# A graph network's edge loop: relus moved to VectorE, single-row fetches in every round of 12 groups

**Profile.** The page is one execution under the profiler, slowest core; times in us unless marked ns, Lnnn a source line. Parts: engine busy times, 40 slices in busy tenths (PEclk is TensorE's granted clock), DMA queues, the critical chain, the costliest instruction groups (busy, mean ns, idle before and its releaser), DMA issues.

```text
span 9353.7 us, 99522 instructions
## 1 busy us (share of the span) xinstructions
PE 4874.0 (52%) x14396; PEld 3048.8 (33%) x14397; DVE 1691.4 (18%) x4182; ACT 990.8 (11%) x1583; POOL 4603.0 (49%) x4920
## 2 busy tenths in 40 slices
PE   5655545555555455554555555554555555545555
PEld 4333333333333233333333333332333333333333
DVE  4111111111111111111111111111111111111111
ACT  3111001000111001010000111110111011101111
POOL 5555545444555354454444455535555454445552
PEclk7555555555555555555555555555555555555555
DMA  3111111111111111111111111111111111111111
GB/s 99 49 44 43 44 41 43 42 40 42 45 43 44 35 42 43 42 43 41 41 42 42 43 43 43 44 38 46 44 44 44 41 44 41 41 42 43 44 45 29
DMA packets 226647, 409.09 MB, mean 44 GB/s; under 512 B 102528, under 2 KB 125443, under 8 KB 225459
## 3 DMA queue, kind: packets, MB, share of 16 engines
q0 software_dynamic: 154464, 316.65, 13.5%
q10 hardware_dynamic: 38032, 69.39, 2.5%
q1 hardware_dynamic: 33579, 18.23, 0.7%
HBM read 378.17 MB, written 25.69 MB: 43 GB/s over the span
## 4 chain that ended last, share of the span: by engine, by line
SPq 61%; issue 37%; DVE 1%; PE 1%; another core or an unknown queue 0%; DMA 0%; ACT 0%; ACTq 0%; DVEq 0%
SPq L336 51%; SPq L333 10%; DVE onehot L790 0%; PE bank L632 0%; DMA out_acc<-x_t 0%; SPq L358 0%; DVE rows L815 0%; SPq L228 0%; PE bank L673 0%; PE bank L623 0%; PE bank L647 0%; PE bank L700 0%; SPq L229 0%; DMA rows<-h_table 0%
## 5 line engine op out<-in xcount | busy, mean ns | idle before, releaser
L399 POOL DMA_INDIRECT rows<-h_table,idx x4827 | 4565.8, 946 | 4652.2 <-PE bank L673 2327.8
L673 PE MATMUL bank<-onehot,rows 128*128 128x64 f32 x9966 | 2218.7, 400 | 4329.7 <-ACT rows L584 3315.8
L673 PEld LDWEIGHTS bank<-onehot,rows 128*128 128x128 f32 x9966 | 2104.4, 308 | 5717.4 <-ACT rows L584 3808.6
L669 PE MATMUL bank<-edgew,attr 65*128 65x512 f32 x2496 | 2237.3, 1009 | 9.4 <-DMA w2s<-w 9.4
L584 ACT ACTIVATE rows<-rows 128x512 f32<-128x512 f32 x1248 | 782.1, 628 | 8038.8 <-DVE rows L928 4959.6
L928 DVE TENSOR_TENSOR rows<-bank,rows 128x512 f32<-128x512 f32 x1248 | 859.0, 688 | 2586.4 <-DMA rows<-h_table 2544.8
L924 DVE TENSOR_TENSOR agg_t<-bank,agg_t 128x64 f32 x1248 | 278.9, 224 | 4203.5 <-remote 1997.1
L669 PEld LDWEIGHTS bank<-edgew,attr 65*128 65x128 f32 x2496 | 669.0, 312 | 281.7 <-issue 281.7
L914 DVE TENSOR_TENSOR onehot<-bank,dst_rel 128x256 f32<-128x256 f32 x1248 | 518.3, 415 | 203.7 <-issue 203.7
L700 PE MATMUL bank<-hid,w2s 128*128 128x512 f32 x300 | 200.0, 788 | 38.4 <-ACT hid L526 33.6
L692 PE MATMUL bank<-agg_t,w1s 128*128 (+1 forms) x150 | 149.1, 1097 | 1.5 <-DVE agg_t L924 1.5
(11 more groups left out here) (83 smaller groups left out, 484.9 us busy)
## 6 DMA issues: line engine op xcount, KB each, us to landing
rows<-h_table SPq DMA_DIRECT2D x13728, 0.5 KB
rows<-h_table ACTq DMA_DIRECT2D x6240, 0.5 KB
rows<-h_table,idx POOLq DMA_INDIRECT x4827
attr<-ea_t ACTq DMA_DIRECT2D x155, 256.0 KB
h_table<-h_n ACTq DMA_DIRECT2D x48, 256.0 KB
h_table<-rows SPq DMA_DIRECT2D x24, 256.0 KB, 3.0
out<-out_acc ACTq DMA_DIRECT2D x24, 256.0 KB
out_acc<-x_t ACTq DMA_DIRECT2D x4, 1280.0 KB, 16.5
```

The source lines that it names most:

```text
L399: return g.indirect_dma_start(dst, None, h_table[l % 2], bass.IndirectOffsetOnAxis(ap=index, axis=0))
L669: return nc.tensor.matmul(dst[0:EP, 0:tiles * D], cols, edgew[:, l, 0:tiles * D], start=True, stop=True)
L673: last = nc.tensor.matmul(dst[:, 0:WIN], rows[0:EP, slot, j, :], onehot[0:EP, hot_slot, j, :], start=(j == 0), stop=(j == tiles - 1))
```

**Starting point.**

| | value |
| --- | --- |
| time, median of 3 | 9368.3 us |
| profiled execution, its own time | 9355.51 us |
| its span | 9353.7 us |
| PE busy | 4874.0 us (52%) |
| POOL busy | 4603.0 us (49%) |
| DVE busy | 1691.4 us (18%) |
| ACT busy | 990.8 us (11%) |
| single rows by SyncE (L336) | 13728 |
| single rows by ScalarE (L574) | 6240 |
| gathers by GpSimd (L399) | 4827, 946 ns each |
| DVE L928 waiting for rows | 2544.8 us, 84 times |

**Reference program.**

```python
h = x_normalised @ enc_w + enc_b
for l in range(3):
    e = edge_attr @ edge_w[l] + edge_b[l]
    msg = relu(h_list[l][src] + e)                 # gather a row of h for every edge
    agg = segment_sum(msg, dst)                    # edges are sorted by dst
    z = (1 + eps[l]) * h_list[l] + agg
    z = relu(z @ mlp_w1[l] + mlp_b1[l]) @ mlp_w2[l] + mlp_b2[l]
    h_list.append(relu(z))
out = x + concat(h_list) @ out_w + out_b
```

**Change tried.** A round has 12 groups, in two halves of 6, in place of 16 in two halves of 8. 416 groups are 34 rounds and one of 8 groups. In each round the last tile of groups 5 and 11 (5 and 6 in the last round) is fetched by single rows, 68 of each tile by SyncE and 60 by ScalarE, with register loads of 24, 24, 20 and of 32, 28 numbers. ScalarE no longer computes relus in the layers: VectorE adds the rows to the edge terms in PSUM and writes the relu from PSUM to the ring, and does the two relus of the node MLP. ScalarE is left with rows, loads of edge attributes and stores of finished units.

```diff
-HB = 8
-RING = 16
+HALVES = ((0, 6), (6, 6))
+HB = 6
+RING = 12
+SLOTS = 16
-SYNC_GROUP, SHARED_GROUP = 14, 13
-SHARED_BY_SYNC = 48
-CHUNK = 16
-ACT_ROWS = 8
+ROW_GROUPS = (5, 11)
+LAST_ROW_GROUPS = (5, 6)
+BY_SYNC = 68
+CHUNKS = {"sync": (24, 24, 20), "act": (32, 28)}
...
+        def fetch_rows(eng, l, b, u, first, chunks, named):
+            for count in chunks:
+                with ExitStack() as held:
+                    at = [held.enter_context(eng.register(f"row_at{next(named)}")) for _ in range(count)]
+                    eng.load(at, row_at[u:u + 1, bass.ds(b * EP + first, count)])
+                    for i in range(count):
+                        row = rows[first + i:first + i + 1, row_groups(b)[u], TG - 1, :]
+                        eng.dma_start(row.bitcast(u8), table_row(l, eng, at[i])).then_inc(fetched_of(b, u), 16)
+                first += count
...
-                    freed(SHARED_GROUP)
-                    fetch_rows(b, 1, SHARED_GROUP, SHARED_BY_SYNC, shared_fetched)
-                    freed(SYNC_GROUP)
-                    fetch_rows(b, 0, SYNC_GROUP, EP, sync_fetched)
+                    for u, group in enumerate(row_groups(b)):
+                        freed(group)
+                        fetch_rows(sp, l, b, u, 0, CHUNKS["sync"], named)
...
-                with act.Fori(0, NFULL) as b:
-                    edge_body(b, RING)
-                edge_body(NFULL, REST)
+                for u in range(2):
+                    fetch_rows(act, l, 0, u, BY_SYNC, CHUNKS["act"], named)
+                with act.Fori(0, NFULL - 1) as c:
+                    for half, (start, n) in enumerate(HALVES):
+                        wait_apart(act, e_done, c * RING + (l * NG + start + n + S0))
+                        load_attr((c + 1) * RING + start, half, n)
+                        store_unit(c, half)
+                        wait_apart(act, agg_done, c * RING + (l * NG + ROW_GROUPS[half] + 1 + S0))
+                        fetch_rows(act, l, c + 1, half, BY_SYNC, CHUNKS["act"], named)
...
+                def relu_z(i, cols=UC):
+                    n = l * NU + i
+                    for c, ps in enumerate((zh_ps, zt_ps)):
+                        dve.wait_ge(z_done, n * HC + (c + 1 + N0))
+                        v.tensor_scalar(hid[:, c, 0:cols], ps[:, 0:cols], b1s[:, l * HC + c:l * HC + c + 1], 0.0,
+                                        ALU.add, ALU.max).then_inc(hid_ready, 1)
...
-                        add_terms(k, e_ps[k % NE_PS], tiles).then_inc(summed, 1)
-                        if kk == 4 and groups - half * HB >= HB:
+                        part = rows[0:EP, k, 0:tiles, :]
+                        total = e_ps[k % NE_PS][0:EP, 0:tiles * D].rearrange("p (t d) -> p t d", d=D)
+                        v.tensor_tensor(total, total, part, ALU.add).then_inc(summed, 1)
+                        dve.wait_ge(summed, first_group + (k + 1 + S0))
+                        v.tensor_scalar(part, total, 0.0, None, ALU.max).then_inc(relued, 1)
+                        if kk in (2, 3, 4) and in_full:
                             with dve.If(unit > 0):
-                                node_take(unit_before(unit))
+                                (relu_z, relu_h, node_take)[kk - 2](unit_before(unit))
```

More of the change, by code:

```diff
@@ L47, in gnn_kernel @@
     NGP = NTE // TG
-    NB = NGP // HB
-    NBU = NG // HB
+    NB = NGP // RING * 2
+    NBU = NFULL * 2 + sum(REST >= start + n for start, n in HALVES)
     L = w1.shape[0]
@@ L56, in gnn_kernel @@
     assert NT % XP == 0 and FIRST % UT == 0 and FIRST < XP and XP % UT == 0 and HC == 2 and NI > 8
-    assert ND * UT + LAST == -(-nodes // P) and NB == -(-NG // HB) and NGP <= P * GR and NI <= NBU
-    assert REST == RING and EP % CHUNK == 0 and SHARED_BY_SYNC % CHUNK == 0
-    assert (EP - SHARED_BY_SYNC) % ACT_ROWS == 0 and (EP - SHARED_BY_SYNC) // ACT_ROWS < SHARED_GROUP < SYNC_GROUP < RING - 1
+    assert ND * UT + LAST == -(-nodes // P) and NGP == (NFULL + 1) * RING and NGP <= P * GR and NI <= NBU
+    assert sum(CHUNKS["sync"]) == BY_SYNC and sum(CHUNKS["act"]) == EP - BY_SYNC
+    assert HALVES[1][0] < REST and max(LAST_ROW_GROUPS) < REST - 1
     h_table = [nc.dram_tensor(f"h_table{u}", (NR * P, D), f32).ap() for u in range(2)]
@@ L79, in gnn_kernel @@
         agg_t = sb("agg_t", [P, NP + WIN])
-        rows = sb("rows", [P, RING, TG, D])
+        rows = sb("rows", [P, SLOTS, TG, D])
         attr = [sb(f"attr{i}", [KA, HB * EP]) for i in range(2)]
@@ L200, in gnn_kernel @@
         row_at_in = sem("row_at_in")
-        sync_fetched = sem("sync_fetched")
-        shared_fetched = sem("shared_fetched")
+        fetched = sems("fetched", 3)
         e_done = sem("e_done")
@@ L252, in unit_before, with row_groups, fetched_of @@
                 "the table holds 1 to ND or 0, and 0 is branched around"))
+        def row_groups(body):
+            return LAST_ROW_GROUPS if isinstance(body, int) and body == NFULL else ROW_GROUPS
+        def fetched_of(body, u):
+            return fetched[2 if u and row_groups(body) == LAST_ROW_GROUPS else u]
         def real_tiles(body, k):
@@ L260, in uses_of_half, with in_half @@
         def uses_of_half(half):
-            return NFULL + (REST > half * HB)
+            return NFULL + (REST > HALVES[half][0])
+        def in_half(k):
+            half = int(k >= HALVES[1][0])
+            return half, k - HALVES[half][0]
         def load_left(eng):
@@ L285, in _ @@
                 load_x(sp, part)
[L286 to L293, removed]
             for i in range(NI):
@@ L306, in _ @@
                     sp.dma_start(idx[0:EP, :], src_t).then_inc(idx_in, 16)
-                    for u, k in enumerate((SYNC_GROUP, SHARED_GROUP)):
+                    for u, k in enumerate(ROW_GROUPS):
                         of_group = src_g.rearrange("(b t) e -> b t e", t=RING * TG)[:, k * TG + TG - 1, :]
-                        sp.dma_start(row_at[u:u + 1, :].rearrange("a (b e) -> a b e", e=EP), of_group.unsqueeze(0))\
-                          .then_inc(row_at_in, 16)
+                        full = row_at[u:u + 1, 0:NFULL * EP].rearrange("a (b e) -> a b e", e=EP)
+                        sp.dma_start(full, of_group[0:NFULL, :].unsqueeze(0)).then_inc(row_at_in, 16)
+                        tile = (NFULL * RING + LAST_ROW_GROUPS[u]) * TG + TG - 1
+                        sp.dma_start(row_at[u:u + 1, NFULL * EP:], src_g[tile:tile + 1, :]).then_inc(row_at_in, 16)
                 if i == 14:
@@ L314, in _ @@
                     sp.dma_start(b2s[:, :], b2).then_inc(s_par, 16)
+                if i == 18:
+                    sp.wait_ge(s_zeroed, 4)
+                    for half, (start, n) in enumerate(HALVES):
+                        sp.dma_start(attr[half][0:KA - 1, 0:n * EP], ea_t[:, start * EP:(start + n) * EP])\
+                          .then_inc(attr_in[half], 16)
+                if 0 <= i - (NI - TG - 2) < TG:
+                    j = i - (NI - TG - 2)
+                    cols = slice(j * D, (j + 1) * D)
+                    sp.dma_start(edgew[j * KE:(j + 1) * KE, :, cols], edge_w.rearrange("l k n -> k l n"))\
+                      .then_inc(s_edgew, 16)
+                    sp.dma_start(edgew[KA - 1:KA, :, cols], edge_b.rearrange("(a l) n -> a l n", a=1))\
+                      .then_inc(s_edgew, 16)
                 if i == 16:
@@ L327, in far_pass @@
                         sp.dma_start(far_attr[0:KA - 1, :], ea_t[:, bass.ds(g * EP, EP)]).then_inc(f_attr, 16)
[L329 to L336, removed]
                 def fetch_body(b):
@@ L419, in _ @@
                         g.wait_ge(idx_in, 16)
-                    if l == 0 and group == HB:
+                    if l == 0 and group == 8:
                         g.wait_ge(s_ready, 1)
@@ L424, in _ @@
                     tiles = min(TG, NTR - group * TG)
-                    if slot in (SYNC_GROUP, SHARED_GROUP):
+                    if slot in row_groups(group // RING):
                         tiles = TG - 1
@@ L434, in _ @@
         def _(act):
-            for s in (hid_ready, h_ready):
-                act.sem_inc(s, N0)
             act.dma_start(encw[:, :], enc_w).then_inc(s_enc, 16)
@@ L520, in _ @@
                 load_weights(l)
[L522 to L536, removed]
                 def store_out(i):
@@ L552, in store_last @@
                        .then_inc(stored, 16)
[L554 to L594, removed]
@@ L596, in _, with load_attr, store_unit @@
-                act.wait_ge(stored, l * NU * 16 + 16)
-                with act.Fori(0, NFULL) as b:
-                    edge_body(b, RING)
-                edge_body(NFULL, REST)
+                def load_attr(first, half, n):
+                    act.dma_start(attr[half][0:KA - 1, 0:n * EP], ea_t[:, bass.ds(first * EP, n * EP)])\
+                       .then_inc(attr_in[half], 16)
+                def store_unit(b, half):
+                    unit = load_unit(act, b * 2 + half)
+                    with act.If(unit > 0):
```

(87 more changed lines are left out.)

**Forecast.** SyncE's queue was taken to bound the kernel: rows, loads, round end and gather delays, 42.2 + 8.9 + 2.5 + 46 x 0.765 = 88.8 us a round, add 162 us over three layers, giving 9,530 us, range 9,170 to 9,800 us.

**Outcome.** Run time went up by 3.6%.

The kernel after takes 9689.6 us (median of 9 runs, 9673.21 to 9726.29); the kernel before took 9359.8 us on the same chips (10 runs, 9327.15 to 9387.62). The ratio is 1.0362, 95% interval 1.0338 to 1.0386: 3.6% slower, some 330 us, where 162 us had been forecast.

What follows compares the result with a forecast made beforehand.

Steps and rivals of the forecast that it cites:

- ScalarE's doubled rows: ScalarE issues twice as many rows beside SyncE, which may slow both; no size given.
- SyncE's list of single-row transfers: SyncE's queue sets the end: 51.0% of the chain to single-row transfers, 9.7% to loads of their row numbers.
- A load of 24 row numbers: SyncE's register load, by slope from shorter loads: 1.56 us; six loads make 8.9 us of a round of 12 groups.
- the rows of SyncE: SyncE's queue: 136 rows in a round of 12 groups, 42.2 us undisturbed; 184 more rows a layer.
- The end of a round: SyncE's queue at each round's end: about 2.5 us, taken over into the round of 12 groups.
- that part is worth nothing by itself: Relus moving from ScalarE to VectorE: no effect, as neither engine is on the path.
- a fixed price of 0.765 us for each gather: GpSimd's row gathers hold SyncE up: 46 x 0.765 us in a round of 12 groups.
- gathers that disturb less when spread: Way to the faster side: 0.69 us a gather, round 85.3 us, end about 9,170 us; chance of faster 0.27.

**Why the prediction was right on the side and too small in size.**

**The main cause.** The kernel became slower because the edge relu left ScalarE. With that relu given back, and ScalarE's rows issued 12 at a time behind it, the changed kernel took 8,823 us in place of 9,690 us; against a kernel with ScalarE's rows issued in the very same pattern but the relu on VectorE (9,768 us) it is 945 us. VectorE's second pass over each group, which comes with the move, is in these 945 us; in rounds of 16 that pass alone cost 1.2%. All the rest of the change, the rounds of 12 with two tiles split between SyncE and ScalarE and the node relus on VectorE, together with that pattern, is worth 5.9% in the other direction (8,823 us against 9,375 us before on the same chip). The measured +3.6% is a gain that the relu's move more than eats. From the other side, the kernel before with nothing but its relus moved took 6.9% longer (10,008 us). ScalarE's doubled rows cost time as well, but they can't by themselves have made the kernel slower: the run of 8,823 us has them too.

**How a relu off the path can do that.** In the changed kernel with the relu given back, each group's relu stood in ScalarE's queue behind the 12 rows that it had to issue. That held the groups back, so GpSimd mostly got its free slots one group at a time: its bursts, gathers without a break between them, had 4.8 gathers in the mean, and 10% of all gathers stood at the seventh place of a burst or later. With the relu on VectorE nothing holds the groups: once the awaited rows land, several are summed in quick succession, and GpSimd often issues 8 or 12 gathers without a break (7.5 in the mean, 30% at the seventh place or later). Such a burst starves the single rows: SyncE got 9 rows out in 10.61 us in one of 12 gathers, against 19 in 5.99 us when GpSimd stood still. Counted by the gathers' places, the shorter bursts account for all that SyncE gained during the gathers: 1.83 of its rows in a gather's time were to be had by them, 1.84 were counted, 1.46 in the changed kernel. That the bursts matter, and not only the relu, is shown too by a kernel that left the relu on VectorE and only made GpSimd pause 1.82 us after each group: 8,201 us, with 2,262 us more work on GpSimd.

The kernel before is no example of short bursts: its rounds of 16 had the relu on ScalarE, behind 8 rows at a time, and bursts as long as those of the changed kernel (7.7 in the mean, 30% at the seventh place or later). So the move did not lengthen the bursts over those of before; it kept the new rounds from having shorter ones.

**Right: what bounds the kernel.** The prediction held that SyncE's list of single-row transfers sets the end and that neither ScalarE nor VectorE is on the path. The trace after has SyncE's queue at 61% of the chain. VectorE's second pass is not quite free: added to the kernel before beside ScalarE's relu, it cost 1.2%.

**Right: most terms of SyncE's own work.** A load of 24 row numbers was put at 1.56 us and took 1.58 us; a row was put at 0.31 us and took 0.32 us; the rows of SyncE were 4.0% more, as counted. The end of a round was put at 2.5 us. That held in the second layer (2.39 us at one of them), but in the first and the third SyncE stood there for about 0.2 us only, some 150 us less in all (an estimate, 2.3 us for each of 66 rounds).

**Wrong: "that part is worth nothing by itself", said of the relus' move.** Moved alone in the kernel before, they cost 6.9% (10,008 us). The step took an engine off the critical path to be without effect. But in the rounds of 12 ScalarE's queue, where it had the relu, set when the slots of the ring came free, and so when the gathers started and what they collided with.

**Wrong: a fixed price of 0.765 us for each gather.** The sum carried it over from rounds of 16 to rounds of 12 as a constant, and the round came out at 90.2 us in the first layer and 92.7 us in the second in place of 88.8 us; without the cheaper end of a round in the first layer the gathers, rows and loads took some 3.7 to 3.9 us a round more than the sum had. The price depends on the gather's place in its burst and on the other queue. Leaving out one gather in each group, which shortened the bursts too, saved 1.14 us a gather; breaking up the bursts saved 1,489 us with no gather less; leaving out ScalarE's rows saved 615 us. The prediction named both directions, gathers that disturb less when spread and ScalarE's doubled rows that slow both, but put neither into the sum. At 0.049 us for each row of ScalarE, the 6,360 rows that the change adds are, as an estimate, some 310 us.

**What stays open.** The +162 us that were forecast and the +330 us that came are near each other partly by chance: the forecast had neither the relu's cost nor the gain of the rest, and its rows and gathers, priced too low, were offset in part by its end of a round, too long for two of the three layers. How that gain of 5.9% divides between shorter lists, longer loads and the wider spacing behind 12 rows a group was not separated. Nor is it shown what makes up the 6.9% in rounds of 16: the mean burst grew only from 7.7 to 8.1 gathers, and that accounts for a small part of the rows that SyncE lost (1.54 in a gather's time before, 1.49 by the longer bursts, 1.23 counted). What inside the chip makes a queue go in steps of 0.70 us isn't shown either. The Trainium skill, page "DMA: Bandwidth & Descriptors", section "SWDGE vs HWDGE vs iDMA", says that transfers from GpSimd and from SyncE or ScalarE feed different internal queues of the same DMA engines, which take turns. That the transfers slow each other is what the runs show, but no run here shows where the rows wait.

**What to carry to other kernels.**

Before an operation is moved off an engine that has nothing to do with the critical path, look at what that engine's order holds back: a slow hand-over may be what spaces out transfers that would collide. Where a list of small transfers sets the end and a second engine's transfers slow it, look at their spacing and not only at their amount: here a pause after each group saved as much (1,489 us) as leaving out a quarter of the gathers (1,428 us). A pause, or any useful work put between the gathers, is quick to try. A price per transfer taken from one schedule doesn't carry over to another.

**What the runs showed of the hardware that was not expected.**

- Unbroken gathers of 128 rows of 512 bytes, one every 1.25 us, slow SyncE's queue the more the longer they go on: its rows in 1.25 us fell from 2.76 at the first gather of a burst to 1.13 at the fourth and 0.69 from the seventh on (3.9 undisturbed). Register moves and loads of the queue were caught in the same steps of about 0.70 us, and after the burst shown above it took 2.5 us until SyncE's queue ran freely again.
- A load of row numbers into registers took 0.717 us for 8 (on ScalarE), 1.137 us for 16 and 1.58 us for those of 24, 24 and 20 taken together (both on SyncE; medians, undisturbed and disturbed together). ScalarE's two loads of 32 and 28 numbers had a median of 1.97 us; when they started at an odd place in the list (32 and 31 numbers from 65 and 97) it was 6.83 us, and none was under 3.98 us. The loads of 32 numbers differ from those before in their start alone (65 in place of 68); whether it is the odd place or another property of the start was not tried.
